# The value unit of each quarter image placed after both query/key units, in a two-layer attention and convolution kernel

**Profiler page.** One profiled execution on the slowest core, in us unless ns is written; L12 is line 12 of the kernel. 1 busy time (PEld: TensorE's weight loads), 2 busy tenths in 40 slices (PEclk: granted clock), 3 DMA queues, 4 the chain that ended last, 5 costly groups with the idle time before them and its releaser, 6 DMA issues.

```text
span 3021.6 us, 58616 instructions
## 1 busy us (share of the span) xinstructions
PE 2878.2 (95%) x20372; PEld 2678.2 (89%) x20372; DVE 2116.4 (70%) x3439; ACT 1545.7 (51%) x2762; POOL 615.8 (20%) x742
## 2 busy tenths in 40 slices
PE   6999999998899999999889999999988999999997
PEld 5899999996799999999779999999967999999996
DVE  5677777686667777768667777767766777776775
ACT  4555555524555555552455555554245555555434
POOL 2344001451200000145120000024412000002531
PEclk9999999999999999999899999999989999999998
DMA  2200000100300000010020000001011000000101
GB/s 74 78 12 8 0 0 0 54 1 1 112 1 0 0 0 0 0 54 1 19 94 1 0 0 0 0 0 54 1 54 60 1 0 0 0 0 0 54 2 56
DMA packets 22771, 59.92 MB, mean 20 GB/s; under 512 B 1890, under 2 KB 4196, under 8 KB 21348
## 3 DMA queue, kind: packets, MB, share of 16 engines
q1 hardware_dynamic: 22628, 58.14, 5.4%
HBM read 37.36 MB, written 20.77 MB: 19 GB/s over the span
## 4 chain that ended last, share of the span: by engine, by line
PE 82%; DVE 9%; issue 5%; ACT 2%; DMA 1%; DVEq 0%; ACTq 0%; SPq 0%
PE ps L399 16%; PE ps L401 16%; PE ps L400 16%; PE ps L323 8%; PE ps L330 7%; PE ps L311 6%; PE ps L312 5%; PE ps L313 5%; DVE vlo L905 1%; DVE ring L905 1%; DVE mx L935 1%; PE ps L441 1%; DVE qk L905 1%; PE ps L336 1%; DVE image L1042 1%
## 5 line engine op out<-in xcount | busy, mean ns | idle before, releaser
L905 DVE TENSOR_TENSOR ring<-ps,ring 128x512 fp32r<-128x512 f32 (+1 forms) x1076 | 737.6, 686 | 641.2 <-ACT ps L766 568.0
L399 PE MATMUL ps<-vhi,ring 128*128 128x258 f32 x4096 | 1161.4, 284 | 0.8
L401 PE MATMUL ps<-vhi,ring 128*128 128x258 f32 x4096 | 1157.6, 283 | 0.0
L400 PE MATMUL ps<-vlo,ring 128*128 128x256 f32 x4096 | 1153.5, 282 | 0.0
L765 ACT ACTIVATE ring<-ps 128x512 fp32r<-128x512 f32 x1024 | 612.4, 598 | 846.0 <-PE ps L323 846.0
L400 PEld LDWEIGHTS ps<-vlo,ring 128*128 128x128 f32 x4096 | 776.5, 190 | 44.8
L399 PEld LDWEIGHTS ps<-vhi,ring 128*128 128x128 f32 x4096 | 777.4, 190 | 36.4 <-DVE stage L1003 6.5
L401 PEld LDWEIGHTS ps<-vhi,ring 128*128 128x128 f32 x4096 | 777.0, 190 | 0.0
L766 ACT ACTIVATE ps<-ps 128x512 f32<-128x512 f32 x1024 | 608.1, 594 | 0.0
L929 DVE TENSOR_REDUCE mx<-ps 128x1 f32<-128x512 f32 x896 | 591.3, 681 | 1.8 <-PE ps L330 1.7
L323 PE MATMUL ps<-qk 128*128 (+1 forms) x1024 | 414.1, 405 | 8.6 <-DVE ring L905 6.2
(11 more groups left out here) (230 smaller groups left out, 4132.2 us busy)
## 6 DMA issues: line engine op xcount, KB each, us to landing
image<-x SPq DMA_DIRECT2D x32, 512.0 KB, 5.2
out<-stage SPq DMA_DIRECT2D x64, 256.0 KB, 4.4
vhi<-d_store SPq DMA_DIRECT2D x4, 1952.0 KB, 8.8
vlo<-d_store SPq DMA_DIRECT2D x4, 1952.0 KB, 13.1
stage<-weights SPq DMA_DIRECT2D x4, 488.0 KB, 3.4
d_store<-whi SPq DMA_DIRECT2D x1, 1952.0 KB, 6.1
d_store<-wlo SPq DMA_DIRECT2D x1, 1952.0 KB, 12.3
stage<-weights SPq DMA_DIRECT2D x6, 288.0 KB, 3.0
```

The costliest lines, as they stand in the source:

```text
L399: pe.matmul(ps[:, qt, 0:VC], hi, vhi_t[:, t, :], start=(t == 0), stop=False)
L400: pe.matmul(ps[:, qt, 0:C], hi, vlo_t[:, t, :], start=False, stop=False)
L401: last = pe.matmul(ps[:, qt, 0:VC], lo, vhi_t[:, t, :], start=False, stop=(t == NT - 1))
L905: return dve.tensor_tensor(o, a, f(b_), ALU.subtract)
```

**Old kernel.**

- time, median of 3: 3020.07 us (3018.13 to 3020.53)
- profiled execution: time / span: 3023.51 us / 3021.6 us
- PE busy: 2878.2 us (95%)
- DVE busy: 2116.4 us (70%)
- ACT busy: 1545.7 us (51%)
- POOL busy: 615.8 us (20%)
- chain that ended last: PE 82%, DVE 9%, issue 5%, ACT 2%

**Computes.**

```python
x1, x2 = (x[:, :E // 2], x[:, E // 2:])
q_l = conv2d(x1, wq, bq, pad=1) * BNS
k_l = conv2d(x1, wk, bk, pad=1) * BNS
v_l = conv2d(x1, wv, bv, pad=1) * BNS
q_h = spectral_transform(x2, w_st1, w_stfu, w_st2) * BNS
...
attn_h = channel_attn(q_h, k_h, v_h, temperature)
attn_l = channel_attn(q_l, k_l, v_l, temperature)   # per head: softmax(l2n(q) l2n(k)^T * temperature) v
attn_h = upsample2x_align(attn_h)
attn = jnp.concatenate([attn_h, attn_l], axis=1)
return conv2d(attn, w_out, b_out)
```

**Patch.** The list of units has, for each window, query/key unit 0, query/key unit 1, value unit, where it had the value unit between them. The last unit is then a value unit, which has no tail, so the calls of the tail after the loop go on ACT and DVE; the tail of the last query/key unit runs in the loop, ahead of (ACT: around) the last head. The place of each Gram product follows from the list.

```diff
-UNITS = [(kind, w, i) for w in range(NWIN) for kind, i in (("qk", 0), ("v", 0), ("qk", 1))]
+UNITS = [(kind, w, i) for w in range(NWIN) for kind, i in (("qk", 0), ("qk", 1), ("v", 0))]
...
                     head_copy(b, u)
                     if u and UNITS[u - 1][0] == "qk":
                         tail_unit(b, u - 1)
-                tail_squares(b, NUNIT - 1)
-                tail_unit(b, NUNIT - 1)
...
                     if u and UNITS[u - 1][0] == "qk":
                         tail(b, u - 1)
                     head(b, u)
-                tail(b, NUNIT - 1)
```

**Outcome.** About level: a run takes 0.19% more time than it did.

| | before | after |
|---|---|---|
| time, median of 20 runs each | 3018.14 us (3009.69 to 3026.62) | 3023.36 us (3013.58 to 3031.17) |
| ratio, 95% interval | | 1.0019 [1.0010, 1.0028] |
| profiled execution: time / span | 3023.51 / 3021.6 us | 3022.28 / 3020.5 us |
| PE / DVE / ACT / POOL busy | 2878.2 / 2116.4 / 1545.7 / 615.8 us | 2876.0 / 2115.6 / 1546.4 / 618.1 us |

The kernel became slower by 0.19%, some 5 us, and lies above the predicted range. The two profiled executions do not show this: that of before took 5 us more than its median, that of after 1 us less than its own. (The sum of the prediction started from 3020.1 us, the median of the first three runs; 2 us of that are the spread of the runs.) So the spans cannot be subtracted; the stretch that the change touches has to be compared image by image.

The account below looks back on a forecast made before the run. The vector engine (DVE) and TensorE were taken to limit the unit stage in turns. Gains of 0.5 us (front) and 0.8 us (end) over four images sum to 5.2 us: 3020.1 - 5.2 = 3014.9 us, range 3007 to 3021.

Parts of the forecast that it names:

- The end: Back of the unit stage: the last tail goes, the pooled ReLU no longer waits behind it; 0.8 us per image recovered.
- the last value head costs nothing: Back of the unit stage: the final value head should end before TensorE's own convolution does, so no cost.
- The front: Start of the unit stage: tail 1 fills DVE's 1.35 us idle time, DVE about 1.3 us ahead; 0.5 us per image kept.
- the same cycle, shifted: Whole unit stage: no unit, head or tail added or removed, so only the stage's two ends can differ.
- The Gram product's wait that the prediction deducted: Front: a Gram product must wait for its tail where TensorE ran freely; of about 1.3 us, 0.5 per image kept.
- The other side that the prediction named: Each window's third unit released a tail later, TensorE idles about 2 us per image: 3025 us; slower by over 0.2%: 0.10.

Follow-up runs that it names:

- a second set: The changed kernel (new order in all windows) run again unaltered, against the kernel before: 3022.07 us (12 runs), 1.0016 [1.0007, 1.0024].
- a third: The changed kernel run once more unaltered, against the kernel before: 3020.13 us (8 runs), 0.9996 [0.9979, 1.0014].

**Why the prediction missed.**

**The main cause.** The new order of the first three windows costs time while POOL slows DVE's instructions, and this outweighs what the end wins. With the first three windows alone reordered the kernel took 3026.2 us against 3018.9 (1.0024 [1.0011, 1.0036]); with POOL's transforms of windows 1 to 3 left out, the new order was not slower but 0.9 us per image faster than the old one (96.8 against 97.7 us for the unit stage, in every image). The path is through TensorE's waits for DVE's tails before the Gram products: 5.0 us in a short image and 6.6 us in a long one with the old order (there 0.9 us more for heads), 5.5 and 8.1 us with the new one. No wait of TensorE, DVE or ACT in the stage ended on POOL, so POOL acts through the time DVE's instructions take. How much of the timed loss this explains is open (below).

**The end: right, and well sized.** It was forecast that dropping the last tail wins not the 4.5 us of its length but the 0.8 us that TensorE had waited for the ReLU behind it. With only the last window reordered the stage was 0.9 us shorter in either of its lengths (103.4 for 104.4, 106.3 for 107.2 us), and TensorE's wait was gone.

**That the last value head costs nothing: right.** In the first image it ended at 680.81 us (680.13 and 0.68), and TensorE's own convolution ran on to the transposes at 682.43.

**The front: wrong, and this step failed.** The prediction held that the new order of the units is the same cycle, shifted, so that only the two ends of the stage can differ; and that at the front tail 1 (the closing steps of the second query/key unit on DVE) would fill a hole of 1.35 us in DVE, of which it kept 0.5 us per image after a Gram product's wait. It took DVE's instruction times along to the new order, although it had itself noted that POOL slowed DVE there. In that stretch they are no property of the instructions: the 144 DVE instructions of the stage took 89.1 to 91.2 us before and 87.2 or 91.8 us after, and 72.8 us with POOL's transforms gone. Moving a tail changes whom the later instructions meet, so the middle of the stage differs too. Measured with the end held equal, the reordered front lost 0.3 us per image in the short way (104.7 against 104.4) and 0.9 us in the long one (108.1 against 107.2), where 0.5 us were to be won. In the short way DVE did get ahead: before its last head it waited 3.24 us for TensorE, where it had waited 0.90. But TensorE got nothing of that, since it waited 5.4 us for tails instead of 5.0. The Gram product's wait that the prediction deducted was real (0.35 us for tail 1 in a short image, 1.45 us in a long one), and other Gram products waited later. With POOL's work gone the whole gain, 0.9 us, is that of the end: there the hole was only 0.2 us, and TensorE was busy 96.3 of 96.8 us and set the pace.

**What the prediction had not seen: the stage has two lengths.** A long image costs 2.8 us more in the old order and 3.4 us in the new. The trace of before had one long image of four, which could be read from it: the stage took 107.2 us in the first image and 104.4 in the others. Long images were 2 of 12 with the old order and 5 of 12 with the new; with the kernels of which only a part was reordered, 4 of 16 with the old front and 8 of 16 with the new. By these counts the front costs 0.5 x 104.7 + 0.5 x 108.1 less 0.75 x 104.4 + 0.25 x 107.2, which is 1.3 us per image, 5.2 us in all, and the end gives back 3.6: a net loss of about 1.6 us.

**The other side that the prediction named** (TensorE idle 2 us per image because the third unit of a window is released a tail later, 3025 us) came close in its time by luck, not by its cause: with the new order TensorE waited for no head in any image of three profiled executions, and without POOL's work the same releases gave no loss.

**What stays open.** The timed loss is 5.2 us (3 to 8.5 by its interval), a second set gave 1.0016 [1.0007, 1.0024], a third 0.9996 [0.9979, 1.0014]. All 40 executions of the new order average 3022.5 us and all 93 of the old one 3018.6 us, a loss of 3.9 us (2.3 to 5.5). The counts account for about 1.6 us. The rest can be more long images than the profiled executions caught, or lie outside the stage: that part scattered between 2596.0 and 2603.8 us over the profiled executions, which hides a difference of this size. Counts of 4 and 8 in 16 are too few to fix the shares, so that the long way is commoner in the new order is likely and not shown; and what tips an image was not settled: with POOL's six memsets moved away from the point where the images part, they parted at POOL's next instruction, and the kernel took 3029.3 us, of which the stages explain only about 4 of 11 us lost.

**What to carry to other kernels.**

Where DVE and POOL both work on SBUF, take no instruction's duration from one order over to another: compare with a run in which POOL's work is left out, which gives the worth of the order alone and the price of the collisions. Filling a hole in one engine is worth something only if the engine that sets the pace waits less for it: ask which of its waits gets shorter. When stages repeat, measure each repetition; two lengths in one execution, as here, can tell of a race between engines, and a change of the order can alter how often the long one comes. The part of a change that only takes a wait off TensorE's path can be kept by itself: reordering the last window alone had the shorter stage in both lengths, though 3016.1 us against 3018.9 (0.9994 [0.9984, 1.0005]) was not clear of noise.

**What the runs showed of the hardware.**

- A DVE `tensor_scalar` (a maximum) over 128x32 elements in SBUF, 0.17 us with POOL idle, took 1.85 or 2.50 us when it began during POOL's 2.08 us subtraction. It ended with that instruction, and in the longer case only with the six memsets behind it, which only write; with the memsets moved away it took 1.85 us in every image. The Trainium skill's page "SBUF — State Buffer", section "Who interferes with whom", has it that a copy or `tensor_scalar` in a two-port mode contends with any GpSimd instruction, a two-input one only with GpSimd's reads; the 2.50 us agree with the first half, and no run here separates the second.
- Beside POOL's transforms DVE's 144 instructions of the stage took about 14 to 19 us more per image (87.2 to 91.8 us busy against 72.8), and the kernel of the old order about 28 us (3018.9 against 2991.0) with the waits and the lower clock that came with them.
- With POOL's work left out the granted clock over the unit stage was 1.00 instead of 0.98: TensorE's wait for tail 0 was 0.5 us where it had been 4.0 us, and the short stretch at the lower level that had followed it did not come (in the first image of the kernel before the granted clock was 0.50, which is 1.2 GHz, between 598 and 600 us, after TensorE had been busy 0.12 of the 4 us from 592 to 596 us).
